# An interaction-network tower: embeddings turned by VectorE and a DRAM scratch instead of by TensorE

### Which function is being tuned?

```python
e = jnp.stack([tbl_f[ids[:, f]] for f in range(32)], axis=1)      # (1024, 32, 32)
x0 = prev = e; outs = []
for W in (filter_0, filter_1):                 # (1, 32*32, 128), (1, 32*128, 128)
    z = jnp.einsum('bhd,bmd->bhmd', x0, prev).reshape(b, h * m, d)
    cur = jax.nn.relu(jnp.einsum('bpd,pn->bnd', z, W[0]))
    prev = cur; outs.append(cur)
z = jnp.sum(jnp.concatenate(outs, axis=1), axis=-1)               # (1024, 256)
h = jnp.concatenate([z, dense_ctx], axis=1)
h = jnp.maximum(h @ W_top1 + b_top1, 0.0)
h = jnp.maximum(h @ W_top2 + b_top2, 0.0)
y = h @ W_top3
```

### Which lines change?

TensorE's turn, its base product and its rotations are gone, with ScalarE's copies of them out of PSUM. VectorE transposes the block's rows in 32x32 squares into `columns`; SyncE writes that to a scratch in DRAM (`turned`, two slots) and reads it back as the base tile (fields repeated four times) and four rotated tiles `rot`, which the multiplies read in SBUF. The fifth pair product (16 pairs of fields) is made once per tile of examples, in the layout of the rows, split there, and turned with the rows; it comes back through the scratch as `last_hl`. The columns of a block are now ordered quarter, dimension, example in the accumulator, and the Relu reads it reordered.

```diff
-PE_AT = {"turn_3": 11, "base_3": 15, "rotate_2": (3, 4, 8, 10, 13), "pairs_1": (1, 3, 5, 7, 7)}
+PE_AT = {"pairs_1": (1, 3, 5, 7, 7)}
+DVE_AT = {"fifth_3": 3, "fifth_low_3": 8, "turn_3": 9, "multiply_2": (6, 7, 11, 12), "pair_low_2": 15,
...
+            def rows_from(slot, first, copies, step, count):
+                return bass.AP(turned.tensor, (slot * TURNED + first) * COLS,
+                               [[step, copies], [COLS, F], [1, count]])
+            def write_columns(k, slot):
+                sp.wait_ge(columns_made, k + 1)
+                for n in range(3):
+                    sp.dma_start(rows_from(slot, F * n, 4, P, P), columns[:, slot, n // 2, :]).then_inc(turned_out, 16)
+            def read_columns(k, slot):
+                sp.wait_ge(turned_out, 48 * (k + 1))
+                wait_count(sp, pair_used, 3 * (k - 1))
+                sp.dma_start(last_hl[:, slot, :].bitcast(F32), rows_from(slot, 2 * F, 2, 0, COLS)).then_inc(last_in[slot], 16)
+                wait_count(sp, paired, 4 * k)
+                sp.dma_start(base[:], rows_from(slot, 0, 4, 0, COLS)).then_inc(base_in, 16)
+                for a in range(4):
+                    sp.dma_start(rot[:, a, :], rows_from(slot, 4 * a, 4, COLS, COLS)).then_inc(rot_in[a], 16)
+            for k in range(BLOCKS):
+                write_columns(k, k % 2)
+                read_columns(k, k % 2)
...
-                        act.activation(base[:], bank[:, TURN, :], ACT.Copy).then_inc(base_ready, 1)
-                        act.activation(last_hl[:], pair_z[:, 0, :], ACT.Copy).then_inc(pair_hi_ready, 1)
-                        act.activation(split_rows[:, :, 0:F], ...).then_inc(staged_hi, 1)
-                        act.activation(x_pair[:], bank[:, TURN, :], ACT.Copy).then_inc(x_pair_ready, 1)
+                    if q == ACT_AT["fifth_high_3"] and has(i, inner, 3) and k3 % PER_TILE == 0:
+                        act.activation(rows[:, tile3 % 2, F:F + HALF_F, :].bitcast(F32R), fifth[:], ACT.Copy
+                                       ).then_inc(fifth_hi, 1)
...
-                    dve.wait_ge(rotated, 5 * (i + ahead) + a + 1)
+                    dve.wait_ge(rot_in[a], 16 * (i + ahead + 1))
...
-                    dve.tensor_tensor(pair_z[:, a % 4, :], bank[:, ROT + (r + ahead + a) % 2, :], base[:], ALU.mult
-                                      ).then_inc(paired, 1)
+                    dve.tensor_tensor(pair_z[:, a, :], rot[:, a, :], base[:], ALU.mult).then_inc(paired, 1)
...
+                    dve.tensor_tensor(fifth[:], rows[:, tile3 % 2, 0:HALF_F, :], rows[:, tile3 % 2, HALF_F:F, :],
+                                      ALU.mult).then_inc(fifth_made, 1)
+                    dve.tensor_tensor(rows[:, tile3 % 2, F + HALF_F:2 * F, :].bitcast(F32R), fifth[:],
+                                      rows[:, tile3 % 2, F:F + HALF_F, :], ALU.subtract).then_inc(fifth_lo, 1)
+                    wait_count(dve, turned_out, 48 * (i + 2))
+                    dve.transpose(columns[:, (r + 3) % 2].rearrange("p h (d b) -> p h d b", d=DQ),
+                                  rows[:, tile3 % 2, :, d0:d0 + DQ].rearrange("p (h f) d -> p h d f", h=2)
+                                  ).then_inc(columns_made, 1)
...
-                    dve.tensor_tensor(last_hl[32:64, :], pair_z[32:64, 0, :], last_hl[32:64, :].bitcast(F32),
-                                      ALU.subtract).then_inc(pair_lo_ready[2], 1)
...
-                pe.matmul(bank[:, ROT + (parity + a) % 2, :], sel[:, SEL_ROT + a, :], x_pair[:], ...)
-                            mm = pe.matmul(bank[:, TURN, P * d:P * d + P], split_rows[:, d, :], ident[:], ...)
-                        pe.matmul(bank[:, TURN, :], sel[:, SEL_BASE, :], x_pair[:], start=True, stop=True)
-                    mm = pe.matmul(acc, w1_e[:], last_hl[:], start=False, stop=True)
+                    mm = pe.matmul(acc, w1_e[0:64, :], last_hl[:, (slot + 1) % 2, :], start=False, stop=True)
```

### What does the profiler show before the change?

The page is one execution under the profiler, slowest core; times in us unless marked ns, Lnnn a source line. Parts: engine busy times, 40 slices in busy tenths (PEclk is TensorE's granted clock), DMA queues, the critical chain, the costliest instruction groups (busy, mean ns, idle before and its releaser), DMA issues.

```text
span 1883.5 us, 34357 instructions
## 1 busy us (share of the span) xinstructions
PE 1780.2 (95%) x7720; PEld 1426.6 (76%) x7720; DVE 1670.8 (89%) x4919; ACT 1455.8 (77%) x4688; POOL 1159.7 (62%) x972
## 2 busy tenths in 40 slices
PE   0899999999999999999999999999999999999998
PEld 0588878888778878887777887878878887888863
DVE  1489989999999999999989999999999999999984
ACT  1788878888788878788778887888878887888760
POOL 7766766676666666666566676666656654544530
PEclk9999999999999999999999999999999999999999
DMA  3244434444344434444344443444444443444440
GB/s 107 50 83 81 82 70 81 81 81 81 70 81 81 81 72 78 81 81 81 72 80 80 77 82 74 80 78 80 80 76 81 81 79 69 80 77 77 80 78 0
DMA packets 46855, 144.27 MB, mean 77 GB/s; under 512 B 8785, under 2 KB 13137, under 8 KB 46578
## 3 DMA queue, kind: packets, MB, share of 16 engines
q0 software_dynamic: 45056, 138.44, 39.1%
q1 hardware_dynamic: 1650, 4.50, 0.7%
HBM read 8.69 MB, written 0.00 MB: 5 GB/s over the span
## 4 chain that ended last, share of the span: by engine, by line
PE 84%; DVE 10%; issue 2%; POOL 2%; ACT 1%; DVEq 0%; DMA 0%; ACTq 0%
PE bank L579 26%; PE bank L581 25%; PE bank L580 25%; DVE pair_lo L426 6%; PE bank L573 4%; DVE chain L455 3%; POOL rows L207 2%; PE bank L685 1%; DVE run L515 1%; ACT work L320 1%; PE bank L597 1%; PE bank L649 1%; PE bank L641 0%; PE bank L639 0%; PE bank L640 0%
## 5 line engine op out<-in xcount | busy, mean ns | idle before, releaser
L320 ACT ACTIVATE work<-bank,x_rows 128x128 f32<-128x128 f32 x4096 | 1168.2, 379 | 297.8 <-PE bank L581 288.6
L455 DVE SCALAR_TENSOR_TENSOR chain<-bank,x_rows,chain 128x128 f32<-128x128 f32 x3072 | 858.9, 341 | 51.5 <-PE bank L581 48.3
L579 PE MATMUL bank<-w_h,cur_h 128*128 128x512 f32 x2048 | 808.5, 395 | 29.5 <-DVE chain L455 23.9
L580 PE MATMUL bank<-w_h,cur_l 128*128 128x512 f32 x2048 | 799.9, 391 | 0.0
L581 PE MATMUL bank<-w_l,cur_h 128*128 128x512 f32 x2048 | 799.8, 391 | 0.0
L232 POOL TENSOR_TENSOR scaled_sum<-work 128x512 f32<-128x512 f32 x256 | 337.0, 1317 | 604.4 <-ACT work L320 477.1
L579 PEld LDWEIGHTS bank<-w_h,cur_h 128*128 128x128 f32 x2048 | 386.4, 189 | 126.1 <-DVE chain L455 36.8
L581 PEld LDWEIGHTS bank<-w_l,cur_h 128*128 128x128 f32 x2048 | 385.9, 188 | 81.8
L580 PEld LDWEIGHTS bank<-w_h,cur_l 128*128 128x128 f32 x2048 | 386.5, 189 | 76.7
L455 DVE SCALAR_TENSOR_TENSOR chain<-bank,x_rows,scaled_sum 128x128 f32<-128x128 f32 x1024 | 286.2, 341 | 69.9 <-PE bank L581 60.3
L207 POOL DMA_INDIRECT rows<-tbl,ids_now x256 | 274.2, 1071 | 62.5 <-issue 59.4
(11 more groups left out here) (65 smaller groups left out, 975.4 us busy)
## 6 DMA issues: line engine op xcount, KB each, us to landing
work<-work POOLq DMA_DIRECT2D x256, 512.0 KB, 4.6
rows<-tbl,ids_now POOLq DMA_INDIRECT x256, 3.1
work<-w SPq DMA_DIRECT2D x1, 2048.0 KB, 10.5
wt_sb<-wt SPq DMA_DIRECT2D x2, 512.0 KB, 9.5
work<-selectors SPq DMA_DIRECT2D x1, 384.0 KB, 3.4
work<-w1a SPq DMA_DIRECT2D x1, 320.0 KB, 4.0
work<-w1b SPq DMA_DIRECT2D x1, 320.0 KB, 5.6
ids_all<-ids SPq DMA_DIRECT2D x1, 128.0 KB, 2.2
```

The source lines that it names most:

```text
L320: mul = act.activation(scaled[:, d, g, N * j:N * j + N], bank[:, U_SCALED + g % 2, N * j:N * j + N], ACT.Copy, scale=x_rows[:, r % 8, f, d ...
L455: dve.scalar_tensor_tensor(chain[:, d, j, :], bank[:, U_CHAINED + g % 2, N * j:N * j + N], x_rows[:, slot % 8, GROUP * (GROUPS + g) + j, d ...
L579: pe.matmul(acc, wh, hi, start=start, stop=False)
L580: pe.matmul(acc, wl, hi, start=False, stop=False)
```

### What were the times without the change?

| | |
|---|---|
| median of 3 runs | 1890.06 us (1883.92 to 1891.6) |
| profiled execution | 1885.35 us, span 1883.5 us |
| granted TensorE clock, mean | 0.995 of full speed |
| TensorE busy | 1780.2 us (95%), 7720 matmuls |
| VectorE busy | 1670.8 us (89%) |
| ScalarE busy | 1455.8 us (77%) |
| GpSimd busy | 1159.7 us (62%) |
| software DMA queue | 138.44 MB, 39.1% of the 16 engines' span |
| chain that ended last | PE 84%, DVE 10%, issue 2%, POOL 2%, ACT 1% |

### What did the forecast say?

TensorE, busy 95%, was taken to set the pace, with VectorE (89%) following. Of a 27.50 us block 1.4 us was to go, 64 x 1.4 = 90 us less a few for the DRAM hop: 1800 us, range 1768 to 1850.

### Did it help?

Slower: a run takes 23.1% more time than it did.

The changed kernel takes 2324.93 us (median of 4 runs, 2321.47 to 2330.59) against 1890.21 us: ratio 1.2311, 95% interval 1.2273 to 1.2348. It is 435 us slower, far outside the range that was forecast. The profiled execution took 2321.47 us, its span is 2318.9 us, and the mean granted TensorE clock fell from 0.995 to 0.911.

What follows compares the result with a forecast made beforehand.

Steps and rivals of the forecast that it cites:

- should land in time: Scratch traffic, about 1.4 MB per block: issued after the last multiply, due some 16 us later, so expected in time.
- the delay of the folds: Loads start with the third group's fold; GpSimd's pair split, then TensorE wait: 1 us more per block, 1950 us; slower 0.11.
- TensorE gets 1.4 us per block back: TensorE, per block: 115 full-width products (26.1 us) become 109 (24.7 us); the short turns go too, some 0.2 us.
- the 90 us: Whole kernel: 64 blocks times 1.4 us saved, less a few us for the DRAM hop at the start.
- VectorE loses 1.1 us per block: VectorE, per block: one multiply and two low parts go, a turn and occasional 512-wide operations come; net 1.1 us less.
- The 24.5 us for both engines: TensorE and VectorE, the two leading engines: both were to come out near 24.5 us per block.
- Multiplies with both operands in SBUF still take 0.68 us: VectorE multiplies reading two SBUF tiles: still 0.68 us, like the low part of the last pair.
- A few us for the DRAM hop at the start: Start of the kernel: the trip through DRAM takes a few us off the 90 us gain.
- A turn of 256 elements at 0.5 us: VectorE's new turn: estimated at 0.5 us from the 0.38 us for 128 strided elements.

### Why was the prediction wrong?

The changed kernel took 2324.9 us where 1800 us was forecast. The step that failed is the price of the new DRAM traffic. The sum put it at nothing, because the traffic "should land in time"; the delay of the folds stood only beside the sum, as a rival, at 1 us per block. It cost 5.9 us per block.

The main cause of the loss is that the scratch traffic through DRAM delays GpSimd's fold DMAs (the accumulating transfers that add one half of a scaled group to the other), and that GpSimd, with one fold on its way at a time, makes TensorE wait for it. The fold went from 4.6 to 7.2 us. Four rounds of sum, issue, landing make a block, which took 34.5 us in place of 27.5 us, and TensorE waits 302 us over the span for the low part of the layer-one result (`cur_l`), which GpSimd makes inside that round. Two runs show it. The old kernel with nothing added but the same scratch traffic, which no instruction reads, took 2269.9 us against 1890.2 us: 380 of the 435 us. With that traffic kept and each sum moved one group later, so that two folds are on their way, its arithmetic was done at 1890.0 us (1881.8 us in the profile of the old kernel), although the folds then landed in 8.2 us. By then 57 of the 64 read-backs had been issued; the rest made the launch last 2043.5 us.

Point by point:

- **TensorE gets 1.4 us per block back: it has less to do, but that bounded nothing any more.** Its matmuls fell from 7720 to 7080 as counted. The work of an engine bounds a block only while no other chain is longer, and the new traffic lengthened the chain through GpSimd. No run shows the 90 us that this was to give.
- **VectorE loses 1.1 us per block: this failed too.** Its busy time rose from 1670.8 to 1709.0 us. The multiplies grew, as told below. The halving of the chains (`halves`), which has both operands in SBUF in either kernel and was left out of the sum as unchanged, went from 702 to 1346 ns, 82 us over the span, because in the new timing it can meet GpSimd's pair split: one took 3.60 us from 1021.70 us, and the split ran from 1022.04 to 1024.75 us. The traffic alone does the same to it in the old kernel, 1327 ns. The 24.5 us for both engines was a little low as well: in one block of the old kernel (976.8 to 1004.3 us) VectorE was busy 26.0 us, which less 1.1 us is 24.9 us.
- **The traffic should land in time, some 16 us after its issue, and so costs nothing: the step that failed.** It looked only at the reader of the loads, not at the folds that share the DMA engines with them. For the reader it nearly held. The first block, with the DMA engines almost free, took from 54.86 us (first read-back issue) to 73.54 us (start of the multiply of the last rotation), and successive rotations, 256 KB each, let their multiplies start 2.6 us apart, about 100 GB/s. Under the folds a round of write and read-back takes 33 to 34 us in the old kernel with two folds, longer than its block. In the changed kernel it hardly shows (VectorE waited 2.4 us for rotations in 400 us), as the block had grown to 34.5 us. With two folds and blocks of about 31.7 us VectorE did wait: in one block the second rotation came 20.1 us after the issue of the base tile, 13.0 us in the first block.
- **The late fold was named as the way to a slower kernel, and priced far too low.** The first links were right: the loads run while the fold of the third group does, and GpSimd waits for it. The last link was not: TensorE was to wait for GpSimd's pair split, and waited 6 us in all for that, 302 us for `cur_l`. The prediction gave the delay 1 us per block and 1950 us. It measured 380 us alone, 5.9 us per block. Two things were missed. Nearly all the slack was gone already: before, a round had 27.5 / 4 = 6.9 us, of which the fold took 4.6 us and the sum 1.3 us, so by this estimate about 1 us was left, and the fold grew by 2.6 us; four times the 1.6 us beyond the slack are 6.4 us of the 7.0 us that the block grew. In the old kernel with the traffic the same estimate (folds at 6.3 us) gives only 2.8 of its 5.9 us, so it is no full account. And a wait of TensorE is followed by a slow stretch: after 4.66 us idle the granted clock was 0.50, its 1.2 GHz level, for 5.3 us, and twelve products started 0.43 us apart instead of 0.227, or 2.4 us more. How the 5.9 us divide between late folds and slow clock was not separated. The Trainium skill, TensorE: Matmul & The Clock Gate, section What's actually happening, gives the same two levels and says that activity releases the throttle; the trace agrees (0.50 behind the wait, 1.00 once TensorE had worked again).
- **Multiplies with both operands in SBUF still take 0.68 us: wrong.** The row it was read from, the low part of the last pair at 0.68 us, is an instruction that seldom meets GpSimd at work: half of its 64 took 0.681 us or less, and one 1.92 us. The multiplies do meet it. In the old kernel with four of the five multiplies reading a tile of zeros in SBUF and nothing else changed, their mean was 1.06 us, and the kernel took 1951.8 us, 61 us more. One that overlapped a sum of GpSimd took 1.44 us, one that did not 0.68 us. The Trainium skill, SBUF — State Buffer, section Who interferes with whom, says that a VectorE instruction with two SBUF inputs contends with a GpSimd instruction that reads SBUF, and that one with at most one SBUF input, outside the two-port performance modes, does not. The trace agrees: from PSUM none of the 320 multiplies of the old kernel took more than 0.692 us, beside the same GpSimd work (one that began at 1018.94 us met a sum of GpSimd that ran until 1019.39 us). In the changed kernel their mean over the span was 0.81 us. How busy GpSimd is does not settle it: with `cur_l` moved ahead of the sum GpSimd was as busy, 51%, and they took 0.99 us. What counts is which operations meet.
- **A few us for the DRAM hop at the start: 38.5 us.** VectorE's first chained product started at 127.1 us instead of 88.6 us, as each of the first blocks waits for its round of write and read-back.
- **A turn of 256 elements at 0.5 us:** it took 0.64 us. Small beside the rest.

With the base tile and rotations read back for a quarter of the partitions, folds landed in 4.8 us and the changed kernel took 1938.4 us. So even with three quarters of the read-back gone it is no faster than the old one. The slower multiplies (1.07 us) and the later start (first chained product at 104.7 us in place of 88.6 us) work against what TensorE saves, but they do not close the account: 1890 us, less the 90 us forecast, plus 16 us of start and the 61 us that such multiplies cost alone, is 1877 us, and where the other 61 us go stays open. With all the traffic and two folds on their way the changed kernel took 2154.5 us, 264 us more than the old one. There VectorE's split of the pairs met GpSimd's (3.83 us on average, 1.90 before), and after the first 150 us TensorE waited 147 us for it and the multiplies 33 us for rotations; the start was 37 us later. How the 264 us divide was not separated. That only the place of GpSimd's split of the layer-one result costs was refuted: with it ahead of the sum the kernel took 2314.7 us, and TensorE waited for GpSimd's next link instead.

### What carries over to other kernels?

A DMA inside a serial round trip (issue, landing, use, next issue) is priced by its landing time under the new traffic, against the slack of one round: ask of every added stream whose transfers it delays, not only whether its own reader gets it in time. Where such a trip is near its limit, a second transfer on its way costs one reordering and takes it off the path; here it gave the changed kernel 170 us, and the arithmetic of the old one with the traffic all but 8 us of its loss. A tile moved from PSUM to SBUF changes what its reader collides with: cost a VectorE instruction with two SBUF operands from a row where GpSimd is at work beside it.

### What did the runs show of the hardware?

- The DMA engines were busy about half of the time in every kernel with the traffic (mean share 0.49 at 800 to 1200 us in the old kernel with it, at 114 GB/s), and yet a 512 KB fold landed 1.7 to 3.6 us later than its 4.6 us. The landing time of a transfer grew long before the busy share neared one. The busy share did not tell it either: with a quarter of the read-back it was 0.50 at 101 GB/s and folds landed in 4.8 us, in the changed kernel 0.48 at 111 GB/s and they landed in 7.2 us. Which property of the full read-back delays them (bytes, or the size of its transfers) was not tried.
- Reads of 256 KB from the scratch, in 2 KB rows, followed each other at about 100 GB/s with little else on the engines. What limits them was not tried.
- An operation of VectorE with both operands in SBUF hardly advances while a tensor operation of GpSimd runs, and ends up to about its own length after it. A pair split took 3.74 us and ended 1.09 us after GpSimd's of 2.70 us, and a multiply of 0.68 us ended 0.55 us after GpSimd's sum. A halving of 0.68 us that had started 0.34 us before GpSimd's pair split still ended 0.55 us after it. With one operand in PSUM the multiplies kept their 0.68 us.
